# A decoder on one core: peak rows on another DMA queue, new openings of two attention streams, and the ternary feed-forward in two interleaved halves

## The diff under test

1. Stream "cross0": the 2 DMAs of the peak rows are issued by SyncE, in its order (behind the 12 DMAs of a later batch), no longer by ScalarE. In the second stream they stay with ScalarE.
2. Openings: both streams get an explicit order for their first batches. In the second, the two memsets of `raw` are cut by batch and moved behind the first norms, the values of two batches are made as soon as both are transposed, the preparation of batch 1 comes behind them, and the 16 DMAs of `v_spread` are issued by ScalarE.
3. The ternary front of the first 8 tiles runs in the last step of the second stream ("t_stats" to "t_diag", on VectorE and GpSimd).
4. The ternary layer is one unrolled order: the front of the second 8 tiles between the chunks of the first half, then the pairs of the first half beside the chunks of the second, then the pairs of the second half. The convolution's diagonal taps are made by ScalarE, no longer by GpSimd, and `hp` has only its border columns cleared.

```diff
@@ -861,6 +861,8 @@
         fill[3] += [("rows", 1), ("y_out", -1), ("ln", 4)]
         fill[4] += [("xn", 4), ("norm0", 0), ("xT", 4)]
         fill[5] += [("y", -1), ("v_rows", 1), ("proj", 4)]
+        for step, what in ((0, "t_stats"), (1, "t_norm"), (3, "t_quant"), (4, "t_diag")):
+            fill[step].append((what, 0))
     else:
...
@@ -889,13 +891,15 @@
         order += [((what, 0), ahead) for what, ahead in fill[u]]
 
 
-    first = []
     if own(0):
-        first = [("ln", 0), ("ln", 1), ("xn", 0), ("xT", 0), ("proj", 0), ("xn", 1), ("ln", 2), ("xT", 1), ("hi", 0), ("mid", 0),
-                 ("stack", 0), ("proj", 1), ("xn", 2), ("ln", 3), ("xT", 2), ("hi", 1), ("mid", 1), ("stack", 1)]
-        for g in range(3, BATCHES):
-            first += [("xn", g)] + ([("ln", g + 1)] if g + 1 < BATCHES else []) + [("xT", g)]
-        first += [("v_all", n) for n in range(4)] + [("v_spread", 0)]
+        first = [("ln", 0), ("ln", 1), ("xn", 0), ("xT", 0), ("ln", 2), ("xn", 1), ("xT", 1), ("proj", 0), ("raw", 0),
+                 ("ln", 3), ("xn", 2), ("xT", 2), ("hi", 0), ("v_all", 0), ("ln", 4), ("xn", 3), ("xT", 3), ("mid", 0), ("stack", 0),
+                 ("ln", 5), ("xn", 4), ("xT", 4), ("v_all", 1), ("ln", 6), ("xn", 5), ("xT", 5), ("ln", 7), ("xn", 6), ("xT", 6),
+                 ("v_all", 2), ("xn", 7), ("xT", 7), ("v_all", 3), ("v_spread", 0), ("raw", 1), ("proj", 1), ("hi", 1), ("mid", 1),
+                 ("stack", 1)]
+    else:
+        first = [("ln", 0), ("ln", 1), ("xn", 0), ("xT", 0), ("proj", 0), ("xn", 1), ("ln", 2), ("xT", 1), ("hi", 0), ("proj", 1),
+                 ("mid", 0), ("stack", 0), ("xn", 2), ("xT", 2), ("hi", 1), ("mid", 1), ("stack", 1)]
 
...
@@ -1083,8 +1089,8 @@
                     b = g % NB
                     if what == "stack":
                         if own(g):
-                            if g == 0:
-                                sp.wait_ge(raw_set, 2)
+                            if g < 2:
+                                sp.wait_ge(raw_set, 2 * g + 2)
                             if g >= 2:
                                 sp.wait_ge(reordered, g - 1)
                             to, rows = raw, g % 2
@@ -1109,10 +1115,11 @@
                         for i in range(RAW):
                             sp.wait_ge(m_ready["w_low"], i + 1)
                             load_expert(sp, chip, RAW + i)
-                    elif what == "v_spread":
-                        sp.wait_ge(v_ready, 4)
-                        for h in range(HEADS):
-                            sp.dma_start(v_raw[8 * h:8 * h + 8, :, :, :], vT[:, h, :, :]).then_inc(v_in, 16)
+                    elif what == "rows" and not causal:
+                        sp.wait_ge(misc_free, use_of["rows", g] + 1)
+                        for a in range(2):
+                            sp.dma_start(stack[64 * a + 48:64 * a + 51, b, :, 0, :], peak_rows[a:48:2, g % 2, :])\
+                              .then_inc(peak_in[g % 2], 16)
...
@@ -1125,14 +1132,15 @@
 
             @block.gpsimd
             def _(pool):
-                if own(0):
-                    for i, at in enumerate((32, 96)):
-                        pool.memset(raw[at:at + 32].bitcast(F32), TWO_MINUS_ONES).then_inc(raw_set, 1)
-                        pool.wait_ge(raw_set, i + 1)
-
                 def do(what, n, g):
                     w = weights(g)
-                    if what == "ln":
+                    if what == "t_stats":
+                        ternary_front_rstd(pool, chip, 0)
+                    elif what == "raw":
+                        for i, at in enumerate((32, 96)):
+                            pool.memset(raw[at:at + 32, g].bitcast(F32), TWO_MINUS_ONES).then_inc(raw_set, 1)
+                            pool.wait_ge(raw_set, 2 * g + i + 1)
...
@@ -1228,6 +1236,10 @@
                         ins.then_inc(proj_free, 1)
                         act.wait_ge(proj_free, g + 1)
                         act.sem_inc(full_ready, 1)
+                    elif what == "v_spread":
+                        act.wait_ge(v_ready, 4)
+                        for h in range(HEADS):
+                            act.dma_start(v_raw[8 * h:8 * h + 8, :, :, :], vT[:, h, :, :]).then_inc(v_in, 16)
                     elif what == "hi":
                         if g >= 2:
                             act.wait_ge(stack_in[(g - 2) % NB], turn(g - 2, NB, STACK_DMAS))
@@ -1249,10 +1261,11 @@
                     elif what == "rows":
                         act.wait_ge(misc_full, use_of["rows", g] + 1)
                         act.activation(peak_rows[:, b, :], misc_b[0:48, :], ACT.Copy).then_inc(misc_free, 1)
-                        act.wait_ge(misc_free, use_of["rows", g] + 1)
-                        for a in range(2):
-                            act.dma_start(stack[64 * a + 48:64 * a + 51, g % NB, :, 0, :], peak_rows[a:48:2, b, :])\
-                               .then_inc(peak_in[b], 16)
+                        if causal:
+                            act.wait_ge(misc_free, use_of["rows", g] + 1)
+                            for a in range(2):
+                                act.dma_start(stack[64 * a + 48:64 * a + 51, g % NB, :, 0, :], peak_rows[a:48:2, b, :])\
+                                   .then_inc(peak_in[b], 16)
...
@@ -1300,7 +1313,11 @@
                     b = g % 2
                     s = g % BATCHES
                     w = weights(g)
-                    if what == "m_stats":
+                    if what in ("t_stats", "t_norm", "t_quant", "t_diag"):
+                        if what == "t_stats":
+                            dve.wait_ge(misc_free, use_of["y", BATCHES + BATCHES // 2 - 1] + 1)
+                        ternary_front(dve, chip, what[2:], 0)
...
@@ -1504,8 +1521,7 @@
                         nc.tensor.transpose(out[:, 0, 0:128], xn[:, g % 2, 0, :], ident[:])
                         nc.tensor.transpose(out[:, 0, 128:256], xn[:, g % 2, 1, :], ident[:]).then_inc(xT_full, 1)
                     elif what == "v_all":
-                        if n == 0:
-                            pe.wait_ge(xT_ready, BATCHES)
+                        pe.wait_ge(xT_ready, nth["xT", 2 * n + 1] + 1)
...
+def ternary_front_rstd(pool, chip, g):
+
+    m, part = chip["ter"], slice(TILES // 2 * g, TILES // 2 * (g + 1))
+    pool.wait_ge(m["stats_ready"], g + 1)
+    pool.tensor_tensor(m["rstd"][:, part], m["var_eps"][:, part], chip["minus_half"][:, 0:TILES // 2], ALU.pow).then_inc(m["rstd_ready"], 1)
+    pool.wait_ge(m["rstd_ready"], g + 1)
+
+
+def ternary_front(dve, chip, what, g, diag_free=None):
+
+    m, x = chip["ter"], chip["x"]
+    first = TILES // 2 * g
+    tiles, part = range(first, first + TILES // 2), slice(first, first + TILES // 2)
+    size, inv, scale, xn = m["size"], m["inv"], m["scale"], m["xn"]
+
+    def link(ins):
+        m["links"] += 1
+        ins.then_inc(m["chain"], 1)
+        dve.wait_ge(m["chain"], m["links"])
+
+    if what == "stats":
+        for t in tiles:
+            ins = dve.bn_stats(m["stats"][:, t, :], x[:, t, :])
+        link(ins)
+        for t in tiles:
+            ins = dve.bn_aggr(m["mean_var"][:, t, :], m["stats"][:, t, :])
+        link(ins)
+        dve.tensor_scalar(m["var_eps"][:, part], m["mean_var"][:, part, 1], LN_EPS, None, ALU.add).then_inc(m["stats_ready"], 1)
+    elif what == "norm":
+        dve.wait_ge(m["rstd_ready"], g + 1)
+        for t in tiles:
+            ins = dve.tensor_scalar(xn[:, t - first, :], x[:, t, :], m["mean_var"][:, t, 0:1], m["rstd"][:, t:t + 1], ALU.subtract, ALU.mult)
+        link(ins)
+        link(dve.tensor_reduce(size[:, part], xn[:], AX.X, ALU.max, apply_absolute_value=True))
+        link(dve.tensor_scalar(size[:, part], size[:, part], 1e-5, None, ALU.max))
+        link(dve.reciprocal(inv[:, part], size[:, part]))
+        link(dve.tensor_scalar(scale[:, part], inv[:, part], 127.0, None, ALU.mult))
+    elif what == "quant":
+        for t in tiles:
+            ins = dve.tensor_scalar(xn[:, t - first, :], xn[:, t - first, :], scale[:, t:t + 1], ROUND, ALU.mult, ALU.add)
+        link(ins)
+        dve.tensor_scalar(m["xq"][:, part, :], xn[:], ROUND, 127.0, ALU.subtract, ALU.min).then_inc(m["xq_ready"], 1)
+        dve.wait_ge(m["xq_ready"], g + 1)
+    elif what == "diag":
+        link(dve.reciprocal(inv[:, part], scale[:, part]))
+        if diag_free is not None:
+            dve.wait_ge(diag_free, g)
+        for t in tiles:
+            ins = dve.tensor_scalar(m["diag"][:, t - first, :], chip["ident"], inv[:, t:t + 1], None, ALU.mult)
+        ins.then_inc(m["diag_ready"], 1)
...
+    order = [("xqT", 0, 0), ("inv", 0, 0), ("stats", 1, 0), ("w1", 0, 0), ("w1", 0, 1), ("norm", 1, 0), ("taps", 0, 0), ("silu", 0, 0),
+             ("w1", 0, 2), ("quant", 1, 0), ("taps", 0, 1), ("silu", 0, 1), ("xqT", 1, 0), ("w1", 0, 3), ("diag", 1, 0),
+             ("taps", 0, 2), ("silu", 0, 2), ("inv", 1, 0), ("taps", 0, 3), ("silu", 0, 3),
```

(173 more changed lines are left out.)

159 lines of the change are left out of this document (49 added, 110 removed).

## The program it belongs to

```python
x = x + _L0_attn_ref(_layernorm(x), ...)                 # segments of 64
x = x + _L0_xattn_ref(_layernorm(x), ctx_1024, ...)      # stream 1: "cross0"
x = x + _L0_ffn_ref(_layernorm(x), ...)                  # experts
x = x + _L1_attn_ref(_layernorm(x), ...)                 # stream 2: "self"
x = x + _L1_xattn_ref(_layernorm(x), ctx_1024, ...)      # stream 2: "cross1"
x = x + _L1_ffn_ref(_layernorm(x), ...)                  # ternary
...
def act_quant(x):
    scale = 127.0 / jnp.clip(jnp.max(jnp.abs(x), axis=-1, keepdims=True), 1e-05)
    return jnp.clip(jnp.round(x * scale), -128, 127) / scale
...
h = bit_linear(x, w1)                  # act_quant(x) @ ternary w1, 128 -> 512
h = depthwise_conv1d(h.transpose(0, 2, 1), conv_w, conv_b).transpose(0, 2, 1)
h = jax.nn.silu(h)
return bit_linear(h, w2)               # act_quant(h) @ ternary w2, 512 -> 128
```

## Baseline

| | before |
|---|---|
| median of 3 runs | 1238.27 us (1233.95 to 1239.27) |
| profiled execution, its own time | 1234.77 us |
| span of the profile | 1232.8 us |
| PE / DVE / ACT / POOL busy | 79% / 64% / 55% / 33% |
| mean granted TensorE clock | 0.887 |
| stream "cross0" | about 319 to 550 us |
| experts | about 550 to 770 us |
| stream "self" and "cross1" | about 770 to 1109 us |
| ternary layer and store of the output | about 1110 to 1233 us |

### One profiled run, no edit

One profiled execution on the slowest core, in us unless ns is written; L12 is line 12 of the kernel. 1 busy time (PEld: TensorE's weight loads), 2 busy tenths in 40 slices (PEclk: granted clock), 3 DMA queues, 4 the chain that ended last, 5 costly groups with the idle time before them and its releaser, 6 DMA issues. The chain is left out here.

```text
span 1232.8 us, 24899 instructions
## 1 busy us (share of the span) xinstructions
PE 975.9 (79%) x9375; PEld 621.3 (50%) x9377; DVE 793.7 (64%) x2011; ACT 677.4 (55%) x1435; POOL 412.0 (33%) x515
## 2 busy tenths in 40 slices
PE   3499999998568888878899998248878788882784
PEld 3377777787323333346667676123344444441343
DVE  6677777765166676617787776545667667637665
ACT  3256666767224555568878786326756556551221
POOL 0587777778232222004312122512113223101000
PEclk9589999999768898989999999566989899995876
DMA  6300000000131423002000000264352342200001
GB/s 202 37 2 2 2 3 2 2 2 2 21 58 30 82 32 54 10 3 68 1 1 1 1 1 1 31 64 53 51 63 47 49 63 48 36 2 0 1 0 34
DMA packets 53040, 35.70 MB, mean 29 GB/s; under 512 B 12679, under 2 KB 49724, under 8 KB 52924
## 3 DMA queue, kind: packets, MB, share of 16 engines
q1 hardware_dynamic: 49516, 32.00, 16.3%
q10 hardware_dynamic: 3408, 2.14, 0.8%
HBM read 11.51 MB, written 1.05 MB: 10 GB/s over the span
## 5 line engine op out<-in xcount | busy, mean ns | idle before, releaser
L1419 DVE TENSOR_REDUCE self_peak<-self_scores 128x4 f32<-128x1024 f32 (+1 forms) x96 | 116.7, 1221 | 73.2 <-PE self_scores L1470 73.1
L1261 ACT ACTIVATE self_probs<-self_scores 128x1024 f32<-128x1024 f32 x96 | 97.9, 1021 | 85.1 <-PE self_scores L1470 61.9
L620 ACT ACTIVATE seg_probs<-seg_scores,seg_neg_peak 128x80 f32<-128x80 f32 x256 | 80.2, 326 | 75.1 <-DVE seg_neg_peak L701 74.3
L1917 DVE TENSOR_TENSOR moe_h_low<-moe_h,moe_h_high 128x512 fp32r<-128x512 f32 x128 | 86.9, 687 | 53.4 <-ACT moe_h_high L1840 53.0
L565 POOL TENSOR_TENSOR seg_swapped<-seg_swapped,table 128x256 f32<-128x256 f32 x128 | 100.4, 784 | 16.3 <-DVE seg_swapped L698 16.3
L1419 DVE TENSOR_REDUCE cross_peak<-cross_scores 128x4 f32<-128x1024 f32 x64 | 77.9, 1224 | 38.5 <-PE cross_scores L1470 38.4
L1831 ACT ACTIVATE moe_h<-moe_h,b 128x512 f32<-128x512 f32 x128 | 84.4, 660 | 23.3 <-PE moe_h L1970 19.3
L1261 ACT ACTIVATE cross_probs<-cross_scores 128x1024 f32<-128x1024 f32 x64 | 65.2, 1021 | 49.9 <-PE cross_scores L1470 46.3
L1806 POOL TENSOR_TENSOR moe_acc<-moe_scaled,moe_acc 128x512 f32<-128x512 f32 x28 | 36.2, 1293 | 133.0 <-DVE moe_scaled L1929 133.0
L1840 ACT ACTIVATE moe_h_high<-moe_h 128x512 fp32r<-128x512 f32 x128 | 76.5, 598 | 4.1
L1623 PE MATMUL self_pv<-self_probs,values 128*32 128x128 f32 (+1 forms) x1024 | 64.8, 350 | 2.1 <-ACT self_o_cols L1265 1.1
(11 more groups left out here) (459 smaller groups left out, 2767.8 us busy)
## 6 DMA issues: line engine op xcount, KB each, us to landing
stack<-cross_part SPq DMA_DIRECT2D x96, 64.0 KB
self_raw<-self_part SPq DMA_DIRECT2D x96, 64.0 KB
stack<-self_part SPq DMA_DIRECT2D x96, 64.0 KB
moe_raw<-in_L_ffn_W SPq DMA_DIRECT2D x16, 256.0 KB, 3.9
stack<-in_L_attn_W_qkv SPq DMA_DIRECT2D x6, 256.0 KB, 4.9
self_v_raw<-self_vT SPq DMA_DIRECT2D x16, 64.0 KB
out<-x SPq DMA_DIRECT2D x1, 1024.0 KB, 5.1
self_y_raw<-self_oT_own SPq DMA_DIRECT2D x32, 24.0 KB
```

The source lines that it names most:

```text
L620: ins = act.activation(probs[:, r, i, :], scores[n % 2][:, A_KEYS * i:A_KEYS * i + A_KEYS], ACT.Exp, bias=neg_peak[:, r, i:i + 1], accum_o ...
L1261: act.activation(probs[:, u % RING, :], pairs[pair_of["exp", g, n]][:], ACT.Exp, scale=w["scale"])\
L1419: dve.reduce_max(to, heads, AX.X).then_inc(max_free, 1)
L1917: dve.tensor_tensor(h_part[1][:, S % RING, :], h_ps[S % RING][:], h_part[0][:, S % RING, :], ALU.subtract)\
```

## Forecast, written ahead of the run

The prediction took engines waiting for one another, not a full engine, as the bound. Its terms, minus 23, minus 5, plus 2, minus 3, minus 8 and plus 6, gave minus 31 us: 1238 to 1208 us, range 1195 to 1224.

## Timing with the edit

The kernel now needs 3.0% less time.

The changed kernel takes 1199.42 us (median of four runs, 1191.12 to 1206.85) against 1236.11 us (four runs, 1232.06 to 1239.27): a ratio of 0.9703, 95% interval 0.963 to 0.9776, 36.7 us less. The forecast was 1208 us, 31 us less than the 1238 of then.

The account below looks back on a forecast made before the run.

Parts of the forecast that it names:

- The front of the ternary layer, half of it beside the last batch and half between the chunks: Ternary layer's head: 28 us with one engine working at a time shrink to about 5 us, minus 23 us.
- The interleaving: Ternary halves up to the store: interleaving closes part of VectorE's idle time, 80 us instead of 85, minus 5 us.
- The last batch's price for the half front beside it: Last batch of the second stream: the first front half costs about 2 us of VectorE's order, plus 2 us.
- ScalarE's issuing in the first stream: "cross0": ScalarE loses 1.49 us of issuing per batch, which held probabilities back about 1.00 us: minus 8 us over eight batches.
- The first rows' wait behind a stack of DMAs: "cross0", first batch: peak rows queue behind twelve DMAs and wait some 6 us longer, plus 6 us.
- The second stream's opening: Second stream's start: memset no longer before the norms, but 12.36 us of issuing moves to ScalarE ahead of batch 1; minus 3 us.
- The sum: Whole kernel: all terms together minus 31 us, from 1238 to about 1208 us.

Follow-up runs that it names:

- second trace of before: The kernel before the change, unaltered, profiled once more on another occasion: span 1231.3 us, one run.
- second pair of traces: Both kernels, unaltered, profiled once more: spans 1231.3 us before and 1194.0 us after; the changed kernel's median there 1196.11 us against 1231.42 us.

## Review

### Why the prediction was right, and where its sizes were off

**Main cause.** The change makes the kernel 36.7 us faster (1236.11 to 1199.42), and the ternary layer accounts for 31 of them: from the last drain of the second stream (ScalarE's last copy of the product of probabilities and values out of PSUM) to the store it takes 91 us where it took 123, in both traces of each kernel within 0.2 us, for 1.0 to 1.5 us more between the first and the last drain ahead of it. Three parts share it, each shown by a run or a row. With the first half's front put back to the head of the layer, that head is 11.5 us longer and the kernel 10.1 us slower (1206.23 against 1196.11 on the same chip). With the halves put one after the other, the stretch behind the head is 91.4 us instead of 79.0 and the kernel 13.4 us slower (1209.55 against 1196.11). The rest of the shorter head is the second half's front, which was done ahead of everything and now fills VectorE's waits between the chunks. The three parts are not independent: without the interleaving, moving the second front in costs 5 us of the old stretch (86.2 to 91.4), and the interleaving gives 12.4 back. The other 5 us lie in the first stream, whose peak rows ScalarE no longer issues.

**The front of the ternary layer, half of it beside the last batch and half between the chunks, forecast at minus 23 us.** Right, and a little small: 24.8 us from the last drain to the first scaled product (36.8 to 11.9). Up to the end of the scale matmuls, where the forecast stopped, the front went from 28.3 us (1110.67 to 1138.96) to 4.3 (1099.06 to 1103.36), and from there to the first product from 2.2 to 1.1.

**The interleaving, forecast at minus 5 us with the other half front moved in.** Right in kind, a little small: minus 7.2 (86.2 to 79.0). VectorE was idle 27.9 of the 86.3 us of this stretch, and is idle 14.2 of 79.0 with 6.4 us more work in it.

**The last batch's price for the half front beside it, forecast at plus 2 us.** Oversized: from first to last drain it was 258.1 to 258.8 us and is 259.6 to 259.8 now, but it is still 259.4 with that half front taken out again, so its own price is 0.2 to 0.4. Where the rest comes from is not shown.

**ScalarE's issuing in the first stream, forecast at minus 8 us.** The mechanism was right, the size was not: 5.2 us (from first to last drain 153.6 us in the second trace of before and 148.4 in that of after, which have the same granted clock in each step). ScalarE's next exponential comes 1.0 us earlier after the drain (1.69 instead of 2.71 us), but only three of seven steps become over 1 us shorter, three 0.3 to 0.8, and the fifth gains nothing (23.33 against 23.34 us), as ScalarE there waits for VectorE until 5.14 us behind the drain with the issuing or without. With the rows alone given back to ScalarE the stream from first to last drain was 3.2 to 4.0 us longer, with a fourth step that ran at a granted clock of 1.00 instead of 0.93; the other six steps were 5.1 us longer. What was mis-sized is the multiplication: one step's wait, read in the other stream, times eight.

**The first rows' wait behind a stack of DMAs, forecast at plus 6 us.** Oversized: they were ready at 362.7 and issued at 365.5, 2.8 us later, and the first drain came at most 1 us later by it (opening of 64.0 to 65.5 us, and 64.2 with the rows given back to ScalarE). The two errors cancel in part, which is luck: the first stream was forecast at minus 2 and gave 5.4 by the second traces (236.4 to 231.0). The first trace of before showed 241.8, and taken alone it would have made 10.8 us of it. The explicit order of that opening is worth 1 us or less: without it the opening took 65.8 us, and the steps behind it were as short as with it.

**The second stream's opening, forecast at minus 3 us.** Both of its mechanisms show: the norms start at once and the first maxima come 28.0 us after the first statistics instead of 37.8, then VectorE waits 13.96 us for batch 1, whose preparation stood behind 11.09 us of issuing on ScalarE, and the first peaks are split 57.3 us after the start instead of 47.2. The sum is not a fixed size. The same code took 72.8, 71.4 and 72.6 us in three traces and 79.3, 77.6 and 79.6 in three others, where before took 74.8 in both. Averaged over the six it gives nothing (75.6 us), so the minus 3 came about in the first three only (2.0 to 3.4 us less), and the other three lost 2.8 to 4.8. In the three long ones VectorE waits 16.1 to 16.9 us for batch 1 instead of 12.4 to 14.0, and the rest of the stream, too, takes 261.1 to 261.4 us instead of 259.4 to 259.8. Windows in the wait show what varies (length, busy PE, PEld, DVE, ACT, POOL, granted clock, DMA share, GB/s), two of the kernel after and two at the same distance from the stream's start in a trace with a long opening (that with the old order in the first stream):

```profile
805.00:810.00 5.00, 0.00 (x0) 0.00 (x0) 0.00 (x0) 0.00 (x0) 0.00 (x0) 0.50 0.64 64
810.00:815.00 5.00, 0.00 (x0) 0.00 (x0) 0.27 (x1) 0.00 (x0) 0.00 (x0) 0.50 0.64 81
```

```profile
811.60:816.60 5.00, 0.00 (x0) 0.00 (x0) 0.00 (x0) 0.00 (x0) 0.00 (x0) 0.50 0.64 57
816.60:821.60 5.00, 0.00 (x0) 0.00 (x0) 0.00 (x0) 0.00 (x0) 0.00 (x0) 0.50 0.65 62
```

Hardly any engine works; the DMA engines are busy at the same share, 0.64 or 0.65, and move 64 to 81 GB/s in the one and 57 to 62 in the other. The kernel before has such a window too, at 0.62 and 74 GB/s. So the share does not rise with the second queue, which fits that the transfers and not their issuing set this wait; no run changes the queue alone. The Trainium skill, DMA: Bandwidth & Descriptors, section "Issuing engines are not separate DMA queues", says that DMAs started by different engines run on the same 16 DMA engines and that a second issuer saves only its time on the sequencer; these windows agree in that the share is 0.64 or 0.65 with two issuers and 0.62 with one. Why the rate differs between executions is open: neither the spread on SyncE again nor the spread behind batch 1 was run. This alternation by 7 us and the 318.9 to 325.6 us that the unchanged layers ahead of the first stream took in the traces are large enough for most of the spread of the changed kernel (1187.88 to 1207.37); that they make it in the executions without a trace is not shown.

**The sum.** Forecast minus 31, median minus 36.7, on the second pair of traces minus 37.3 (1231.3 to 1194.0). The first pair differs by 6.5 us more, 5.3 of it in the first stream of the kernel before and 2.3 in the experts, whose code is unchanged. The missing 5 to 6 us are the ternary layer (5 more than forecast) and the first stream (3 more), against a second opening that gave 2.0 to 3.4 in three traces and cost 2.8 to 4.8 in three.

### What to carry to other kernels

Where a layer's head runs on one engine after another, half of it can go beside the last batch of the layer ahead, and the other half into the waits of the layer's own first chunks. Read the idle time of the engine that carries the most there. That it exceeds what is moved in is not enough: here it was 27.9 us for 6.4 to 7.5 us more of VectorE's work, and the stretch still grew by 5.2 us until the two halves were interleaved.

A wait read in one step of a pipeline must not be multiplied by the number of steps: look at which steps have another engine's work on the same path. Compare steps at the same granted clock: one step at 1.00 instead of 0.93 hid 1.2 of 5.1 us here.

A second issuing queue helps the engine that is freed from issuing, and delays the one that now issues (ScalarE stood still for 11.22 us); in this opening, where the DMA engines' own share stayed flat, it gave nothing on average.

### What was unexpected of the hardware

A small VectorE instruction is stretched by a memset on GpSimd. In the kernel before, two instructions that take 0.17 us elsewhere took 2.69 and 3.22 us while GpSimd wrote `raw` for 7.07 us; with the memset of one batch, 3.70 us, in its place two took 1.50 and 1.07 us. The second traces of both kernels repeat the four numbers. Timelines of before and after:

```profile
771.49 2.69 DVE L1375 TENSOR_SCALAR self_var_eps<-self_mean_var 128x2 f32<-128x2 f32 x1
...
774.53 3.22 DVE L1375 TENSOR_SCALAR self_var_eps<-self_mean_var 128x2 f32<-128x2 f32 x1
```

```profile
764.12 3.70 POOL L1141 MEMSET self_raw<- 32x2048 f32 x2
...
764.44 1.50 DVE L1392 TENSOR_SCALAR self_var_eps<-self_mean_var 128x2 f32<-128x2 f32 x1
...
766.78 1.07 DVE L1392 TENSOR_SCALAR self_var_eps<-self_mean_var 128x2 f32<-128x2 f32 x1
```

The Trainium skill, SBUF — State Buffer, section "SBUF: two separate sides", describes a port pair that GpSimd shares with VectorE's instructions of certain kinds (in a 2-port performance mode, or with two SBUF inputs against a GpSimd instruction that reads SBUF), under an exclusive lock held for a whole instruction. The trace agrees in this: each of the four ends at about the time at which one of the two memsets of its pair should, by half of the pair's time (774.2 and 777.7 before, 766.0 and 767.8 after). That it is the port, and that these small instructions are of such a kind, was not tested by a run of its own.
